# Two layers of a conditioned sequence model on one core: four PSUM banks for the exponentials at the end of attention, and the second layer's weights split in halves at other places

## What was changed

In the tail, the third and fourth score product of a step get banks of their own: banks 2 and 3 in the first five steps, and banks 0 and 1 in the last, where `up` already uses 2 and 3. Each product then waits for the exponential four before it. DVE computes the tail's normalised rows (`ln_xhat_dve`) between the two halves of the first layer's W1 instead of behind both.

The second layer's weights are split half by half. W1's first half is split during frame 3 (high part behind tile 4 on ACT, low part behind tile 5 on DVE); its second half gets its high part at the end of frame 3 and its low part behind tile 0 of frame 4. W2's first half is split at the end of frame 3, the low part ahead of the residual; its second half gets its high part behind tile 1 of frame 4 and its low part behind tile 3.

```diff
+        def exp_bank(b, s, j):
+
+            if isinstance(b, int) and b == B and j >= 2:
+                return bank[j] if s < LAG - 1 else bank[T_BANK + j - 2]
+            return bank[4 + j % 2]
...
-                    a.activation(PTV[:, kt, j, :], bank[4 + j % 2], ACT.Exp, scale=SCALE).then_inc(exp_done, 1)
+                    a.activation(PTV[:, kt, j, :], exp_bank(b, s, j), ACT.Exp, scale=SCALE).then_inc(exp_done, 1)
...
+            def w1_hi(c):
+
+                act.wait_ge(ffn["up_full"], FT * (B - 1) + WN * (c + 1))
+                at = slice(c * WN * P, (c + 1) * WN * P)
+                a.activation(W1P[:, 0, :, at], RAW1.rearrange("p (k n) -> p k n", k=KT)[:, :, at], ACT.Copy)\
+                    .then_inc(ffn["w1_hi"], 1)
+
+            def w2_hi(c):
+
+                if c == 0:
+                    act.wait_ge(ffn["down_ft"], (FT - 1) * (B - 1) + WN)
+                else:
+                    act.wait_ge(ffn["down_full"], 2 * B)
+                at = slice(c * WN, (c + 1) * WN)
+                a.activation(W2P[:, 0, at, :], RAW2.rearrange("p (f n) -> p f n", f=FT)[:, at, :], ACT.Copy)\
+                    .then_inc(ffn["w2_hi"], 1)
...
+                    if new_layer and ft == 4:
+                        act.wait_ge(s_raw1, 32)
+                        w1_hi(0)
                     if with_next and ft == (7 if with_s5 else 5):
                         xnf_out(f + 1, 1 if new_layer else layer)
-                if new_layer:
-
-                    act.wait_ge(s_raw1, 32)
-                    act.wait_ge(n["up_full"], FT * B)
-                    for c in range(W_CHUNKS):
-                        at = slice(c * WN * P, (c + 1) * WN * P)
-                        a.activation(W1P[:, 0, :, at], RAW1.rearrange("p (k n) -> p k n", k=KT)[:, :, at], ACT.Copy)\
-                            .then_inc(n["w1_hi"], 1)
-                if new_layer:
-                    act.wait_ge(n["down_full"], 2 * B)
-                    for c in range(W_CHUNKS):
-                        at = slice(c * WN, (c + 1) * WN)
-                        a.activation(W2P[:, 0, at, :], RAW2.rearrange("p (f n) -> p f n", f=FT)[:, at, :], ACT.Copy)\
-                            .then_inc(n["w2_hi"], 1)
+                    if new_layer and ft == 7:
+                        w2_hi(0)
+                        w1_hi(1)
+                    if isinstance(f, int) and f == B and ft == 1:
+                        w2_hi(1)
...
-                        w1_lo(0, WRAW[:, :], True)
+                        w1_lo(0, WRAW[:, :], True, [0])
                         ln_xhat_dve(dve, LN_FFN, 0)
+                        w1_lo(0, WRAW[:, :], True, [1])
...
                     if with_s5:
                         s5_step(f, ft)
+                    if new_layer and ft == 5:
+                        w1_lo(1, RAW1, False, [0])
+                    if isinstance(f, int) and f == B and ft == 0:
+                        w1_lo(1, RAW1, False, [1])
...
                         ln_xhat_dve(dve, norm_next(f, with_s5), ffn_batch(f + 1, next_layer))
+                        if isinstance(f, int) and f == B:
+                            w2_lo(1, RAW2, False, [1])
                 if with_next:
                     xn_split(f + 1)
-                new_layer = isinstance(f, int) and f == B - 1
                 if new_layer:
-                    w1_lo(1, RAW1, False)
+                    w2_lo(1, RAW2, False, [0])
                 residual(f, layer)
...
-                if new_layer:
-                    w2_lo(1, RAW2, False)
...
-                if not (isinstance(g, int) and g == 0 and j < 2):
+                if isinstance(b, int) and b == B and (s > 0 or j >= 2):
+                    if s == 0:
+                        pe.wait_ge(s1_free, 2 * H * B)
+                    elif s == LAG - 1 and j >= 2:
+                        pe.wait_ge(ffn["xnf"], 2)
+                    else:
+                        pe.wait_ge(exp_done, 4 * g + (j - 3))
+                elif not (isinstance(g, int) and g == 0 and j < 2):
                     pe.wait_ge(exp_done, 4 * g + (j - 1))
...
-                mm(bank[4 + j % 2], KS[at, h // 2, kt * P:(kt + 1) * P], QS[at, h // 2, :], True, True)\
+                mm(exp_bank(b, s, j), KS[at, h // 2, kt * P:(kt + 1) * P], QS[at, h // 2, :], True, True)\
                     .then_inc(s2_full, 1)
...
                 if positive(f) or ft >= 2:
                     pe.wait_ge(ffn["h_hi"], FT * f + (ft - 1))
+                else:
+                    pe.wait_ge(exp_done, 4 * H * B - 4 + (ft - 1))
```

More of the change, by code:

```diff
@@ L1094, in lo_of, with w1_lo @@
                 return v.tensor_tensor(to, raw, hi.bitcast(F32), ALU.subtract)
-            def w1_lo(layer, raw, with_hi):
-                for c in range(W_CHUNKS):
+            def w1_lo(layer, raw, with_hi, chunks=range(W_CHUNKS)):
+                for c in chunks:
                     at, k_n = slice(c * WN * P, (c + 1) * WN * P), raw.rearrange("p (k n) -> p k n", k=KT)
@@ L1103, in w1_lo, with w2_lo @@
                     lo_of(W1P[:, 1, :, at], k_n[:, :, at], W1P[:, 0, :, at]).then_inc(ffn["w1_lo"], 1)
-            def w2_lo(layer, raw, with_hi):
-                for c in range(W_CHUNKS):
+            def w2_lo(layer, raw, with_hi, chunks=range(W_CHUNKS)):
+                for c in chunks:
                     at, f_n = slice(c * WN, (c + 1) * WN), raw.rearrange("p (f n) -> p f n", f=FT)
@@ L1222, in ffn_frame @@
             def ffn_frame(f, layer, with_s5, with_next, next_s5):
+                new_layer = isinstance(f, int) and f == B - 1
                 for ft in range(FT):
```

## What the kernel has to compute

```python
# layer 0: x is (4, 512, 256), 16 heads of 16
xn = modulate(layernorm(x), t_emb)
q, k, v = (split_heads(xn @ w + b) for w, b in ((wq, bq), (wk, bk), (wv, bv)))
attn = softmax(einsum("bhqd,bhkd->bhqk", q, k) / 4)
x = x + (merge(attn @ v) @ wo + bo)
x = x + gelu(modulate(layernorm(x), t_emb) @ w1 + b1) @ w2 + b2      # w1 (256, 1024), w2 (1024, 256)
# layer 1
y = x
y = y + gate_a * s5(modulate(ln(y), t))        # a scan over the 512 rows, 64 complex states
y = y + gate_ff * (gelu_tanh(modulate(ln(y), t) @ W1 + b1) @ W2 + b2)
```

## Where the time went without the edit

| | |
|---|---|
| time, median of 3 runs | 527.93 us (527.28 to 528.97) |
| the profiled execution's own time | 523.54 us |
| its span in the profile | 521.7 us |
| PE busy | 475.2 us, 91% |
| DVE busy | 384.7 us, 74% |
| ACT busy | 293.9 us, 56% |
| POOL busy | 155.2 us, 30% |
| chain that ended last, by engine | PE 69%, DVE 12%, ACT 5%, DMA 5%, issue 4% |

### One profiled run, no edit

The page is one execution under the profiler, slowest core; times in us unless marked ns, Lnnn a source line. Parts: engine busy times, 40 slices in busy tenths (PEclk is TensorE's granted clock), DMA queues, the critical chain, the costliest instruction groups (busy, mean ns, idle before and its releaser), DMA issues.

```text
span 521.7 us, 8767 instructions
## 1 busy us (share of the span) xinstructions
PE 475.2 (91%) x2866; PEld 314.1 (60%) x2866; DVE 384.7 (74%) x615; ACT 293.9 (56%) x513; POOL 155.2 (30%) x337
## 2 busy tenths in 40 slices
PE   4688799899998999999988899999999789999996
PEld 3365344334643445433433499898989678898985
DVE  3268677988689877888785575899997998847433
ACT  2323467678376675777677744646555754444451
POOL 4126477301003010375771032504032243122100
PEclk9989799999999999999999999999999989999999
DMA  8855224512343222434202050010101001101011
GB/s 305 256 126 106 58 43 82 161 31 59 80 83 82 51 53 59 82 83 82 43 3 82 15 197 2 8 34 0 40 1 41 0 2 41 41 1 40 0 40 41
DMA packets 18384, 33.35 MB, mean 64 GB/s; under 512 B 2096, under 2 KB 7856, under 8 KB 17584
## 3 DMA queue, kind: packets, MB, share of 16 engines
q1 hardware_dynamic: 18352, 32.94, 25.0%
HBM read 11.70 MB, written 2.10 MB: 26 GB/s over the span
## 4 chain that ended last, share of the span: by engine, by line
PE 69%; DVE 12%; ACT 5%; DMA 5%; issue 4%; SPq 3%; POOL 1%; DVEq 0%; ACTq 0%; POOLq 0%
PE bank L1271 47%; PE banks L1271 17%; ACT PT L891 2%; DVE MX L1087 2%; DMA PT<-PT 2%; PE banks L369 2%; PE bank L1344 1%; DVE STAT L344 1%; DMA PT<-in_wmod 1%; DMA STK<-STK 1%; DVE STK L1094 1%; ACT AO L944 1%; SPq L421 1%; PE bank L1348 1%; DVE XN L375 1%
## 5 line engine op out<-in xcount | busy, mean ns | idle before, releaser
L1271 PE MATMUL bank<-STK 128*128 128x256 f32 (+1 forms) x1024 | 203.8, 330 | 15.9 <-ACT PT L891 8.3
L1271 PEld LDWEIGHTS bank<-STK 128*128 128x128 f32 (+1 forms) x1024 | 140.1, 190 | 92.8 <-ACT PT L891 64.3
L891 ACT ACTIVATE PT<-bank 128x512 f32<-128x512 f32 x256 | 139.0, 597 | 59.2 <-PE bank L1271 57.8
L1087 DVE TENSOR_REDUCE MX<-banks 128x2 f32<-128x1024 f32 x128 | 154.9, 1221 | 20.7 <-PE banks L1271 19.8
L1271 PE MATMUL banks<-XN,STK 128*128 128x512 f32 x384 | 101.1, 402 | 1.1 <-ACT STK L906 0.6
L1271 PE MATMUL banks<-STK 64*128 64x512 f32 x256 | 97.1, 472 | 1.9 <-DMA STK<-STK 1.5
L899 ACT ACTIVATE PT<-banks,VEC_SB 128x512 f32<-128x512 f32 x64 | 44.1, 690 | 83.9 <-PE banks L1271 78.4
L1094 DVE TENSOR_TENSOR STK<-PT,STK 128x512 fp32r<-128x512 f32 (+1 forms) x68 | 51.4, 761 | 43.7 <-ACT STK L906 43.5
L1271 PEld LDWEIGHTS banks<-XN,STK 128*128 128x128 f32 x384 | 68.8, 190 | 18.4 <-ACT STK L906 3.9
L1271 PE MATMUL bank<-PT,AO 128*32 128x512 f32 x512 | 68.9, 610 | 0.0
L354 POOL TENSOR_SCALAR VE<-MV 128x4 f32<-128x4 f32 x16 | 7.8, 488 | 158.0 <-DVE MV L348 158.0
(11 more groups left out here) (127 smaller groups left out, 479.3 us busy)
## 6 DMA issues: line engine op xcount, KB each, us to landing
STK<-STK SPq DMA_DIRECT2D x64, 256.0 KB, 4.2
PT<-in_wmod SPq DMA_DIRECT2D x1, 2560.0 KB, 12.0
X<-in_x SPq DMA_DIRECT2D x4, 512.0 KB, 13.2
WRAW<-in_w SPq DMA_DIRECT2D x2, 1024.0 KB, 6.5
PT<-in_w SPq DMA_DIRECT2D x2, 1024.0 KB, 8.5
PT<-PT SPq DMA_DIRECT2D x16, 128.0 KB, 2.3
out_y<-X SPq DMA_DIRECT2D x8, 256.0 KB, 2.2
WRAW<-in_wqkv SPq DMA_DIRECT2D x1, 768.0 KB, 6.5
```

Of the source, the lines that this page charges most:

```text
L891: a.activation(PTV[:, kt, j, :], bank[4 + j % 2], ACT.Exp, scale=SCALE).then_inc(exp_done, 1)
L1087: v.reduce_max(MX[:, (s // 4) % 2, :, (s // 2) % 2, 2 * (s % 2) + half], PS1[:, 2 * half:2 * half + 2, :], AX_X).then_inc(s1_free, 1)
L1271: return nc.tensor.matmul(out_, lhsT, rhs, start=start, stop=stop, skip_group_check=True)
```

## Measured

The edit saved 1.5% of the run time.

The kernel after the change takes 517.8 us (517.22 to 518.25, 4 runs); runs of the kernel before beside them had a median of 527.61 us (523.13 to 528.97, 4 runs). The ratio is 0.9852 (95% interval 0.9803 to 0.99). On another occasion the same two kernels gave 518.2 us (4 runs) and 524.73 us (7 runs), ratio 0.9875 (0.9805 to 0.9946). The forecast, 5.8 us less and so 522.1 us, was right in its direction and, by the ratio, in its size: 0.9852 of the 527.93 us from which it started is 520.1 us, inside its range of 519.0 to 525.5 us.

A forecast was written before the change was run, and what follows sets the result against it. PE and ACT waiting on each other bound the tail of attention, DVE the change of layer. Gains of 2.4 + 3.4 = 5.8 us took 527.9 us to 522.1 us, range 519.0 to 525.5 us.

The forecast's parts named there:

- the tail of attention: End of attention: with four banks PE runs a whole step ahead; 2.4 us of about 4 us of gaps kept.
- the change of layer: Into frame 4: 3.6 us from an earlier down product plus 1.8 us of clock, less about 2 us, leaves 3.4 us.
- five idle gaps of ACT: Tail of attention: ACT idles 0.82 us after four exponentials; about five such gaps, 4 us, half to two thirds recovered.
- one of the waits it named: Tail of attention: third step needs the last maxima by DMA; layer norm's transposes precede the fourth in PE's order.
- The late load of W2: Behind the tail: W1's second half and so W2's load come some 2 us later, at worst eating the tail's gain.
- The first down product of frame 4: Change of layer: PE stands 3.49 us before it; with less splitting by DVE ahead, it starts some 3.6 us earlier.
- The clock behind that stop: Frame 4, after PE's 3.49 us stop: granted clock 0.84 over 11 us, 1.8 us lost, which should mostly be regained.
- What is given back in frame 4: Frame 4: the deferred 2.4 us lie in DVE's chain to the last down product, so about 2 us are taken back.

## Looking back

### Why the prediction was right, and where its sum was off

The forecast was a sum of 5.8 us, 2.4 in the tail of attention and 3.4 at the change of layer. The traces show 6.0 us, 4.2 and 1.8. That the sums agree is luck: one term was 1.8 us too small and the other 1.6 us too large. The mechanisms named were the right ones; their sizes were not.

The main cause of the gain is the tail of attention. There the scores went through two banks, and ACT idled about 0.82 us in four of the six steps while PE was at the product with V. With four banks, and the norm between the halves of W1, the first product of the feed-forward starts 14.2 us after attention's last maximum instead of 18.4 us, 4.2 us earlier, and the kernel with the tail's part alone took 520.43 us against 524.45 us (ratio 0.9923, 0.9879 to 0.9968). With the norm put back behind both halves the changed kernel took 518.9 us against 518.2 us, a difference that the times don't tell from nothing; in its one trace the tail was 2.4 us longer, with a fall of the clock in it, so the earlier norm may be part of the gain. The splitting of the second layer's weights adds 1.8 us in the trace; alone it took 523.69 us against 524.45 us (0.9964, 0.9922 to 1.0006), which its times don't tell from nothing.

**The tail, 2.4 us forecast, 4.2 us measured.** The forecast counted five idle gaps of ACT, 4 us (there are four of 0.82 us, 3.3 us), and kept half to two thirds of them. That came out: the last exponential ends 2.7 us earlier, and what held the rest was one of the waits it named, the norm, whose transposes stop PE for 1.65 us and ACT for 2.17 us before the fourth step. The term that was missing is what follows the exponentials. Before, PE finished the last scores only when ACT was nearly done, so the first product of the feed-forward (1.65 us) stood behind them, and ACT then waited 1.03 us for it. With four banks PE is ahead: the product starts at 287.99 us, before the last four exponentials (288.08 to 290.20 us), and ACT goes on without a gap at 290.22 us. The late load of W2, which the forecast feared too, cost nothing: DVE begins with W2 at 288.05 us and has split it by 291.9 us, ahead of the first down product at 295.06 us.

**The first down product of frame 4, 3.6 us forecast, 3.6 us measured.** It came 8.76 us after the frame's first product before and comes 5.15 us after it now. Of the four quarters (about 1.2 us each) that DVE split ahead of it, one is left there; the other three are the 3.6 us.

**The clock behind that stop, 1.8 us forecast, 0.8 us measured.** The step multiplied the low clock's duration by its loss and put all of it on the path. With PE kept busy through the stop of the kernel before, the granted clock was 1.00 where it had been 0.63 and 0.51, and frame 4 took 32.65 us instead of 33.49 us. The rest did not reach the end of the frame, which DVE sets: PE waits for it before the last down product for 1.23 us with the clock held and 1.21 us without. In the changed kernel the clock fell again, behind a 1.79 us stop, and that cost nothing: with the weights' part alone it stayed at 1.00 behind the same stop, and the frame took 31.70 us against 31.72 us. The Trainium skill (TensorE: Matmul & The Clock Gate, Part 1) has a gate that halves 2.4 GHz to 1.2 GHz when the array has been idle and opens again with activity; the two levels and the falls behind stops of 3.49 and 1.79 us agree with these traces. The fall behind no wait longer than 1.08 us, told below, does not look like idleness.

**What is given back in frame 4, 2 us forecast, 2.7 us measured (3.6 less the 0.95 that is left).** That the two deferred quarters (about 1.2 us each) lie in DVE's chain to the last down product, and would take most of the gain back, was right. Two traces with the granted clock at 1.00 throughout the frame show it: with PE kept busy through the stop and the weights split as before, the frame took 32.65 us; with the weights split in halves it took 31.70 us. Of the 3.6 us, 2.1 are left where the frame's second norm starts, behind the deferred quarter of W1, and 0.95 behind the deferred quarter of W2. So the frame's 1.8 us are 0.8 of the clock and 0.95 of the splitting.

The scan takes 3.31 us after the change and 1.23 us before, but that is not what was given back. An add of POOL runs beside it, and in the kernel before the same add ran beside a multiplication, which took 2.89 us instead of 0.68. With the weights split as before and the clock held, the scan took 3.31 us as well. The meeting can be moved: with POOL's add held until after the scan, the scan took 1.22 us, the add met a later multiplication (2.21 us instead of 0.69) and the frame took 30.72 instead of 31.72 us, 1.0 us that the change left lying. The Trainium skill (GPSIMD Engine Reference, Key points) says that GpSimd shares its SBUF interfaces with VectorE and contends with instructions that have two SBUF inputs; the scan and the multiplication have two, and the trace agrees, 3.31 against 1.22 us and 2.21 against 0.69 us.

**Why the median moved by 9.8 us when the instructions gained 6.0.** The first comparison's four runs of the kernel before (median 527.61 us) were long for that kernel: its profiled execution took 523.54 us, 23 other runs had a median of 524.45 us and 7 more 524.73 us. The repeated comparison gave 6.5 us, and the interval of the first, 5.3 to 10.4 us, holds 6.0. The clock of those four runs is not on record; in the others the time goes with the mean granted clock: runs of the kernel before at 0.975 or lower took 527.4 us and more, those at 0.985 or higher 521.8 to 524.8 us. One trace shows a place where such time goes: in a kernel with the old tail, which took 527.5 us, the clock was near 0.5 for about 10 us at the end of attention, and all that followed came 4.4 us later. Of 50 runs of kernels with the old tail 12 had a mean clock of 0.980 or lower, of 24 with the new tail none; at 0.984 or lower it was 22 and 10, the same share. That the new tail spares the kernel long spells is possible from these counts and not shown: the trace of each long run would have to be seen, and the changed kernel with the norm put back had a short fall in its tail too.

### What to carry to other kernels

Where two engines pass work back and forth through two banks, and one of them has another product in its order, give the pair as many banks as one whole step has outputs, and count not only the gaps of the slower engine: the faster one also reaches what follows earlier, here 1.5 us of 4.2 (4.2 less the 2.7 by which the exponentials end earlier). Work deferred past a stop comes back where it lies in the chain that sets the end: moving the stop's 3.6 us away left 0.95 us at the end of the frame, since 2.4 us of the work were put into that chain. A low clock is worth its full loss only where TensorE itself sets the end, here 0.8 of 1.7 us in one place and nothing in another. Before an unusually long instruction is called new, look for the same meeting in the kernel before. Before a median is compared with a sum from one trace, compare the granted clock of the runs on both sides.

### What was unexpected of the hardware

- In one execution the clock fell at the end of attention where PE's longest wait in the 30 us before had been 1.08 us, and stayed at 0.50 for about 10 us. In another execution it stayed at 1.00 behind the same wait. PE was busy 1.66 and 1.26 of 2 us in the windows around its beginning.
- Behind stops of nearly the same length (1.79 and 1.76 us) it fell in one execution and not in another, and the time of the frame was the same, 31.72 and 31.70 us.
- A scan of 128x512 on DVE took 1.22 us alone and 3.31 us beside a POOL add with two inputs in SBUF; a multiplication took 0.69 us alone and 2.21 to 2.89 us beside it.
